# A graph network's attention steps: the first row of logits made in two parts

## The edit

For the first tile of each step the logits of the first two chunks are issued earlier. In step one TensorE makes them before it turns the last tile of features; in step two between the turning of the last selected tile and that tile's scores. They wait for the first eight tiles of QKT only, and ScalarE stages the queries of that first row earlier. The third chunk comes where all three came before. VectorE takes the first row's maximum in two parts and joins them with a small operation. The two groups of banks and the two QS buffers change places between the steps, as the second step's first logits go to banks 3 to 5 (banks 0 to 2 hold the turned tile). One QS buffer is zeroed at the start of the program, and two semaphores for constants become one.

```diff
--- before.py
+++ after.py
@@ -44,10 +44,10 @@
 
 
     sem_names = """
-        const_id0 const_ready x0_in x1_in x3_in scal_in w_in attn_w_in wpart_ready wtot_done
+        const_ready x0_in x1_in x3_in scal_in w_in attn_w_in wpart_ready wtot_done
         w12_done w12_kept sqrt_in sqrt_out link row0_in row1_in deg_done rsum_done l0_product
         l0_scaled l0_half at0_in at1_in p1_product p1_added a_high a_rest a_mid a_low p2_product
-        p2_added p3_product p3_added p4_product p4_added q_a q_b xi_ready xi_turned xi_copied
+        p2_added p3_product p3_added p4_product p4_added logits_part q_a q_b xi_ready xi_turned xi_copied
         sup_done sup_a sup_b sup_c q_ready q_staged logits nmax exp_done pt_turned pt_copied
         att_done ln_stats ln_affine ln_tile pads_ready h3_ready h3_turned h3_copied g0_done g1_done qk_done
         g0_kept g1_kept xa_ready xa_turned xa_copied xu_done xu_kept g2_done qk2_done qk2_kept
@@ -233,6 +233,9 @@
                 body(2 * p + 1, 1, p)
             body(NT - 1, 0, NT // 2)
         return run
+
+    def logits_at(s, i):
+        return (s + i) % 2 * 1536
 
     def two_back(e, sem, t, base=0):
 
@@ -432,15 +435,16 @@
 
         @block.gpsimd
         def _(e):
-            e.memset(ident, 0.0).then_inc(S["const_id0"], 1)
-            e.memset(identb, 0.0).then_inc(S["const_id0"], 1)
-            e.memset(ones, 1.0).then_inc(S["const_id0"], 1)
-            e.memset(far, FAR).then_inc(S["const_id0"], 1)
-            e.wait_ge(S["const_id0"], 3)
+            e.memset(ident, 0.0).then_inc(S["const_ready"], 1)
+            e.memset(identb, 0.0).then_inc(S["const_ready"], 1)
+            e.memset(ones, 1.0).then_inc(S["const_ready"], 1)
+            e.memset(far, FAR).then_inc(S["const_ready"], 1)
+            e.wait_ge(S["const_ready"], 4)
             e.affine_select(out=ident, in_=ident, compare_op=ALU.not_equal, fill=1.0, base=0,
                             pattern=[[-1, P]], channel_multiplier=1).then_inc(S["const_ready"], 1)
             e.affine_select(out=identb, in_=identb, compare_op=ALU.not_equal, fill=1.0, base=0,
                             pattern=[[-1, P]], channel_multiplier=1).then_inc(S["const_ready"], 1)
+            e.memset(QS[1][0:ATTN, :], 0.0).then_inc(S["pads_ready"], 1)
             e.wait_ge(S["beta_in"], 16)
             for t in range(NT):
                 e.wait_ge(S["h3_ready"], t + 1)
@@ -448,7 +452,7 @@
             e.wait_ge(S["ln_tile"], 2 * NT)
             for b in range(2):
                 e.memset(PT[b][:, N:NP], 0.0).then_inc(S["pads_ready"], 1)
-                e.memset(QS[b][0:ATTN, :], 0.0).then_inc(S["pads_ready"], 1)
+            e.memset(QS[0][0:ATTN, :], 0.0).then_inc(S["pads_ready"], 1)
 
             ops = [0]
 
@@ -540,6 +544,13 @@
                     split_mid(SPLIT_AT.index(t))
             copy_xi(NT - 1)
 
+            def stage_q(s, i):
+
+                t = LOGIT_ROWS[i]
+                if NT * s + i >= 2:
+                    e.wait_ge(S["logits"], NT * s + i - 1)
+                e.activation(QS[(s + i + 1) % 2][ATTN:, :], QKT[0:ATTN, t * P:(t + 1) * P], ACT.Copy).then_inc(S["q_staged"], 1)
+
             def keep_turned(t):
                 e.wait_ge(S["h3_turned"], t + 1)
                 e.activation(F[3][:, t, :], bank(2 + t % 2), ACT.Copy).then_inc(S["h3_copied"], 1)
@@ -560,25 +571,20 @@
                     keep_turned(t - 1)
                 if t >= 2:
                     keep_qk(t - 2)
+                if t == NT - 2:
+                    e.wait_ge(S["qk_kept"], LOGIT_ROWS[0] + 1)
+                    stage_q(0, 0)
             keep_turned(NT - 1)
             keep_qk(NT - 2)
             keep_qk(NT - 1)
             e.wait_ge(S["qk_kept"], NT)
 
-            def stage_q(s, i):
-
-                t = LOGIT_ROWS[i]
-                if NT * s + i >= 2:
-                    e.wait_ge(S["logits"], NT * s + i - 1)
-                e.activation(QS[i % 2][ATTN:, :], QKT[0:ATTN, t * P:(t + 1) * P], ACT.Copy).then_inc(S["q_staged"], 1)
-
             def softmax(s):
-                stage_q(s, 0)
                 for i, t in enumerate(LOGIT_ROWS):
                     if i < NT - 1:
                         stage_q(s, i + 1)
                     e.wait_ge(S["nmax"], NT * s + i + 1)
-                    at_ = i % 2 * 1536
+                    at_ = logits_at(s, i)
                     e.activation(E[:, t, :], ps[:, at_:at_ + N], ACT.Exp, bias=nmax[:, t:t + 1], accum_out=Zs[:, t:t + 1]).then_inc(S["exp_done"], 1)
 
             def above(s, g, j):
@@ -742,6 +748,7 @@
             scale_p(9)
             scores(8)
             turned_late(9)
+            stage_q(1, 0)
             scale_p(10)
             scores(9)
             turned_late(10)
@@ -1126,9 +1133,17 @@
                     split_low(t + 3)
 
             def row_max(s, i):
-                t = LOGIT_ROWS[i]
+                t, at_ = LOGIT_ROWS[i], logits_at(s, i)
                 e.wait_ge(S["logits"], NT * s + i + 1)
-                e.tensor_reduce(out=nmax[:, t:t + 1], in_=ps[:, i % 2 * 1536:i % 2 * 1536 + N], op=ALU.max, axis=AX_X, negate=True).then_inc(S["nmax"], 1)
+                e.tensor_reduce(out=nmax[:, t:t + 1], in_=ps[:, at_:at_ + N], op=ALU.max, axis=AX_X, negate=True).then_inc(S["nmax"], 1)
+
+            def first_row_max(s):
+                t, at_ = LOGIT_ROWS[0], logits_at(s, 0)
+                for c, (a, z, sem, n) in enumerate(((0, CHUNKS[1][1], "logits_part", s + 1), (CHUNKS[2][0], N, "logits", NT * s + 1))):
+                    e.wait_ge(S[sem], n)
+                    mark(e.tensor_reduce(out=small[:, 10 + c:11 + c], in_=ps[:, at_ + a:at_ + z], op=ALU.max, axis=AX_X, negate=True))
+                e.wait_ge(S["link"], chain[0])
+                e.tensor_tensor(out=nmax[:, t:t + 1], in0=small[:, 10:11], in1=small[:, 11:12], op=ALU.min).then_inc(S["nmax"], 1)
 
             passes, mids = [0], [0]
 
@@ -1287,7 +1302,8 @@
             FINISH_Y = {6: at_6, 7: at_7, 8: at_8, 9: at_9}
             for s, add_p in enumerate((add_p3, add_p4)):
                 link(e.memset(mid[:, OWN_COLUMNS], 0.5))
-                for i in range(ROWS_AT_START):
+                first_row_max(s)
+                for i in range(1, ROWS_AT_START):
                     row_max(s, i)
                 for r in range(ROUNDS):
                     if r == 2:
@@ -1473,8 +1489,7 @@
                     last.then_inc(S[f"{name}_product"], 1)
                 return body
 
-            e.wait_ge(S["const_id0"], 3)
-            e.wait_ge(S["const_ready"], 2)
+            e.wait_ge(S["const_ready"], 6)
             e.wait_ge(S["attn_w_in"], 48)
             for c in range(DC):
                 last = e.matmul(bank(7)[:, c * ATTN:(c + 1) * ATTN], w1t[:, c * P:(c + 1) * P], w2, start=True, stop=True)
@@ -1582,20 +1597,39 @@
                     turn_h3(t - 1)
                 if t >= 2:
                     project_h3(t - 2)
+            def logits_of(s, i, c):
+                a, z = CHUNKS[c]
+                at_ = logits_at(s, i)
+                return e.matmul(ps[:, at_ + a:at_ + z], QS[(s + i + 1) % 2], QKT[:, a:z], start=True, stop=True)
+
+            def first_logits(s):
+                e.wait_ge(S["q_staged"], NT * s + 1)
+                if s:
+                    e.wait_ge(S["exp_done"], NT)
+                    e.wait_ge(S["pick3"], NT)
+                    e.wait_ge(S["qk2_kept"], CHUNKS[1][1] // P)
+                else:
+                    e.wait_ge(S["qk_kept"], CHUNKS[1][1] // P)
+                logits_of(s, 0, 0)
+                logits_of(s, 0, 1).then_inc(S["logits_part"], 1)
+
+            def logits(s):
+                logits_of(s, 0, 2).then_inc(S["logits"], 1)
+                for i in range(1, NT):
+                    e.wait_ge(S["q_staged"], NT * s + i + 1)
+                    if NT * s + i >= 2:
+                        e.wait_ge(S["exp_done"], NT * s + i - 1)
+                    for c in range(len(CHUNKS)):
+                        last = logits_of(s, i, c)
+                    last.then_inc(S["logits"], 1)
+
+            e.wait_ge(S["pads_ready"], 1)
+            first_logits(0)
             turn_h3(NT - 1)
             project_h3(NT - 2)
             project_h3(NT - 1)
             e.wait_ge(S["qk_kept"], NT)
             e.wait_ge(S["pads_ready"], 4)
-
-            def logits(s):
-                for i in range(NT):
-                    e.wait_ge(S["q_staged"], NT * s + i + 1)
-                    if NT * s + i >= 2:
-                        e.wait_ge(S["exp_done"], NT * s + i - 1)
-                    for a, z in CHUNKS:
-                        last = e.matmul(ps[:, i % 2 * 1536 + a:i % 2 * 1536 + z], QS[i % 2], QKT[:, a:z], start=True, stop=True)
-                    last.then_inc(S["logits"], 1)
 
             def turn_pt(n, b):
 
@@ -1739,6 +1773,8 @@
                 late_scores(t)
                 if t < NT - 1:
                     turn_pt(t + 1, (t + 1) % 2)
+                if t == NT - 2:
```

(1 more changed line is left out.)

## The program it belongs to

```python
def layer(X, S, W1, W2, W3, U1_0, U1_1, U2_0, U2_1, gamma, beta):   # the third of four layers
    def adj_from_feats(Xa):
        logits = (Xa @ W1) @ W2 @ (Xa @ W3).T
        probs = softmax(logits, axis=1)
        # keep the largest entries of each row, as many as reach a sum of 0.9, and normalise again
        order = argsort(-logits, axis=1)
        vals = take_along_axis(logits, order, axis=1)
        csum = cumsum(softmax(vals, axis=1), axis=1)
        keep = arange(n)[None, :] < (sum(csum < 0.9, axis=1) + 1)[:, None]
        return softmax(scatter(where(keep, vals, -inf), order), axis=1)

    R = (S + eye(n)) / sum(S + eye(n), axis=1)
    Z, Xf, Xa = 0, X, X
    for s in range(2):
        A = adj_from_feats(Xa)
        Xf = R @ Xf
        Xa = A @ Xa
        Z = Z + (Xf @ U1s[s] + Xa @ U2s[s])
    return layernorm(X + Z) * gamma + beta

# x is 1354 x 512, adj 1354 x 1354, all f32; four layers, each x = x + layer(relu(layernorm(x)), adj):
# a product of three matrices; a 4-bit quantised graph convolution; the layer above;
# graph attention with 8 heads and an MLP of four levels
```

## Where the time went without the edit

| | before |
|---|---|
| time, median of 3 runs | 1675.99 us (1674.46 to 1677.91) |
| the profiled execution: its time, its span | 1677.55 us, 1675.2 us |
| TensorE (PE) busy, share of the span | 1388.2 us, 83% |
| VectorE (DVE) | 1430.3 us, 85% |
| ScalarE (ACT) | 1110.4 us, 66% |
| GpSimd (POOL) | 666.7 us, 40% |
| chain that ended last, by engine | PE 41%, DVE 24%, issue 15%, POOL 12%, ACT 8% |

### One profiled run, no edit

The page is one execution under the profiler, slowest core; times in us unless marked ns, Lnnn a source line. Parts: engine busy times, 40 slices in busy tenths (PEclk is TensorE's granted clock), DMA queues, the critical chain, the costliest instruction groups (busy, mean ns, idle before and its releaser), DMA issues.

```text
span 1675.2 us, 13547 instructions
## 1 busy us (share of the span) xinstructions
PE 1388.2 (83%) x4001; PEld 673.8 (40%) x4001; DVE 1430.3 (85%) x2116; ACT 1110.4 (66%) x1751; POOL 666.7 (40%) x489
## 2 busy tenths in 40 slices
PE   6999999976999960677799999889899006998998
PEld 3444444542444430354344444444464003444443
DVE  6654666579999999996999999998979999898973
ACT  3301215348999999974799999999737005778762
POOL 0000002204656666520356665554000007999950
PEclk9999999998999985798899999889989557999999
DMA  7702232010012100000201111210406111121201
GB/s 289 267 0 69 104 120 87 18 69 1 0 35 69 52 1 0 1 0 1 85 1 35 36 51 35 83 77 18 138 36 206 36 65 61 40 74 60 67 22 66
DMA packets 30032, 103.69 MB, mean 62 GB/s; under 512 B 4961, under 2 KB 5857, under 8 KB 29833
## 3 DMA queue, kind: packets, MB, share of 16 engines
q1 hardware_dynamic: 29960, 102.86, 17.6%
HBM read 96.99 MB, written 5.86 MB: 61 GB/s over the span
## 4 chain that ended last, share of the span: by engine, by line
PE 41%; DVE 24%; issue 15%; POOL 12%; ACT 8%; DMA 0%; SPq 0%; ACTq 0%; DVEq 0%; POOLq 0%
PE ps L1461 12%; POOL arena L485 11%; DVE arena L1341 8%; PE ps L1488 5%; PE ps L1708 4%; DVE arena L1144 4%; PE ps L1535 4%; PE ps L1557 3%; DVE ps L1144 3%; PE ps L1765 2%; PE ps L1505 2%; DVE ps L1257 2%; PE ps L1806 2%; ACT arena L602 1%; ACT arena L594 1%
## 5 line engine op out<-in xcount | busy, mean ns | idle before, releaser
L1461 PE MATMUL ps<-arena 128*128 128x512 f32 x858 | 377.7, 596 | 13.0 <-ACT arena L672 11.7
L1144 DVE SCALAR_TENSOR_TENSOR arena<-arena 128x1354 bf16<-128x1354 f32 x182 | 294.8, 1622 | 0.6
L471 POOL TENSOR_SCALAR arena<-arena 128x1 f32<-128x1 f32 x192 | 180.7, 941 | 262.5 <-ACT arena L594 261.0
L594 ACT ACTIVATE arena<-arena 128x1354 bf16<-128x1354 f32 x192 | 273.5, 1424 | 9.7 <-POOL arena L465 3.7
L602 ACT ACTIVATE arena<-arena 128x1354 bf16<-128x1354 f32 x192 | 270.8, 1410 | 0.0
L485 POOL TENSOR_TENSOR arena<-arena 128x1354 f32<-128x1354 f32 x68 | 219.7, 3269 | 94.0 <-DVE arena L1424 94.0
L1144 DVE SCALAR_TENSOR_TENSOR ps<-arena 128x1354 f32<-128x1354 f32 x154 | 251.2, 1631 | 0.8 <-DVE arena L1159 0.3
L1461 PEld LDWEIGHTS ps<-arena 128*128 128x128 f32 x858 | 163.3, 191 | 215.4 <-issue 199.0
L472 POOL TENSOR_SCALAR arena<-arena 128x1 f32<-128x1 f32 x192 | 238.3, 1241 | 18.6
L1806 PE MATMUL ps<-arena 128*128 128x512 f32 x528 | 209.1, 555 | 18.4 <-ACT arena L886 11.4
L1557 PE MATMUL ps<-arena 128*128 128x512 f32 (+2 forms) x568 | 188.3, 483 | 17.4 <-ACT arena L680 12.8
(11 more groups left out here) (198 smaller groups left out, 1819.1 us busy)
## 6 DMA issues: line engine op xcount, KB each, us to landing
arena<-adjT_blocks SPq DMA_DIRECT2D x44, 704.0 KB, 4.1
arena<-score_rows SPq DMA_DIRECT2D x23, 677.0 KB, 4.2
arena<-adj_rows SPq DMA_DIRECT2D x22, 704.0 KB, 4.2
arena<-adjT_rows SPq DMA_DIRECT2D x22, 704.0 KB, 5.5
arena<-L_gnn_U SPq DMA_DIRECT2D x4, 1024.0 KB, 9.1
x_spill<-arena SPq DMA_DIRECT2D x1, 2816.0 KB, 9.1
arena<-x_spill SPq DMA_DIRECT2D x1, 2816.0 KB, 10.8
arena<-x SPq DMA_DIRECT2D x1, 2048.0 KB, 10.9
```

The source lines that it names most:

```text
L471: step(e.tensor_scalar(ge[:, c], signs[:, c], float(N), mid[:, c], ALU.add, ALU.mult))
L594: e.activation(ACT_SCRATCH[0], E[:, t, :], ACT.Sign, bias=mid[:, t:t + 1], accum_out=signs[:, t:t + 1]).then_inc(S["act_sum"], 1)
L1144: e.scalar_tensor_tensor(out=scratch, in0=E[:, t, :], scalar=mid[:, t:t + 1], in1=E[:, t, :], op0=ALU.is_gt, op1=ALU.mult, accum_out=Fm[:, ...
L1461: last = e.matmul(acc, lhs[:, k, :], rhs[:, k, :], start=(k == 0), stop=(k == NT - 1 and not last_open))
```

## Timing with the edit

New time over old: 0.9952, so close to no change.

The changed kernel takes 1668.43 us (median of 6 runs, 1668.01 to 1669.53), beside 1676.72 us for the kernel before in the same comparison: the ratio is 0.9952, 95% interval 0.9942 to 0.9962, so 8.3 us less by the medians and 6.4 to 9.7 us by the interval.

A forecast was written before the change was run, and what follows sets the result against it. The prediction took a short serial chain at each attention step's start as the bound, with VectorE the limit soon after. Gains of 2.7 and 2.4 us summed to 5.1 us: 1675.99 - 5.1 = 1670.9 us, range 1668.5 to 1674.5.

The forecast's parts named there:

- Two of three chunks and most of the maximum leave the chain: Start of each attention step, last key tile through logits and maximum to exponential: third maximum 2.7 and 2.4 us sooner.
- behind VectorE alone: Row two's maximum, step one: gains about 2.2 us, less than the first exponential's 2.8 us, as only VectorE delays it.
- Everything behind moves forward by what the chain gives, and no more: Search and all after it: VectorE soon limits without a gap, so the time given back, 5.1 us, moves everything forward.
- The early chunks fit into TensorE's gaps: Before the last tile: 1.81 us fits 2.63 us idle in step one; step two's 1.43 us gap delays scores up to 0.4 us.
- The rival, that a late wait of the early chunks would hold up the last tile: TensorE's queue, ahead of the last turning: holds the chain up 1 to 2 us in a step, 1678 us; no separate chance.
- The other rival, that waits behind the search swallow part of the shift: Behind the search: other waits absorb part of the shift, giving 1673 to 1675 us; milder, no separate chance given.

## Afterwards

### Why the prediction was right in its direction and short in its size

The kernel became 8.3 us faster (1676.72 to 1668.43 us, ratio 0.9952, interval 0.9942 to 0.9962); 5.1 us had been forecast.

- **Two of three chunks and most of the maximum leave the chain: right, and about the size forecast.** The forecast was 2.7 us in step one and 2.4 us in step two. Measured with TensorE at the same clock, the way from the last addition of the layer before to the third row maximum fell from 15.91 to 13.05 us in step one, 2.86 us. In step two, from the last selected row's scan to the third maximum, it fell from 24.56 to 21.91 us, 2.65 us, but here the clock was not the same: other traces have 25.5 and 25.7 us with the old order and 20.2 to 23.0 us with the new one, so the size of this term rests on the times. With the change in step one only the kernel took 1673.89 us, 2.5 us less than before by the ratio; with the change in step two only 1674.21 us, 2.7 us less. The main cause of the measured outcome is this shorter chain: 5.2 to 5.5 of 8.3 us. One reading in it was wrong: the second row's maximum does not wait "behind VectorE alone", but had waited 0.63 us for TensorE before and waited 1.58 us for it after; the third maximum, by which the sum goes, came without a wait.
- **Everything behind moves forward by what the chain gives, and no more: this step failed.** It rested on "VectorE is the limit, alternating maxima and halvings without a gap", and the sum put nothing for what lies behind. The instructions there are the same, but VectorE has gaps among them, at two additions that wait for TensorE: 1.03 and 4.08 us before, none and 2.70 us after. So the way from step two's third maximum to the last scan fell from 432.80 to 430.28 us. TensorE's rows in it were faster: a product behind 8.56 us of idle TensorE took 11.17 instead of 12.42 us, a small product of weights 3.63 instead of 4.43 us, and the turning behind it 1.42 instead of 2.61 us. The granted clock over 18 us around that idle time was 0.81 instead of 0.72. A delay showed that this is the missing term: with 0.8 us of useless work on VectorE in step two, and both chains as short as in the changed kernel, it took 1672.50 us, 3.8 us more than the 1668.70 us of the changed kernel without it, run beside it. The product, the weights, VectorE's two idle times and the way were back near the values of before, at 12.49, 4.61, 1.36 and 3.88, and 433.07 us. So the sum lacked a term of about 2.5 us that stands in no chain of the kernel before: 5.5 + 2.5 = 8.0 us.
- **The early chunks fit into TensorE's gaps: right in step one, mis-sized in step two.** In step one they took 1.88 us (forecast 1.81 us) of a gap of 2.63 us and delayed nothing. In step two they were to make the late scores start up to 0.4 us later in a gap of 1.43 us; at a granted clock of 0.62 they took 2.96 us, and the late scores began 2.59 us behind the turning instead of 1.43 us, so 1.16 us later. The late scores then ran in 2.62 instead of 4.11 us, at granted clock 1.00, which made up for it and was not in the forecast. In the trace with the change in step two only, both ran fast (1.88 and 2.62 us) and the late scores began 1.55 us behind the turning, 0.12 us later than before.
- **A gain that the two traces suggest and the runs do not bear out.** In the profiled execution before, the last turning and projections of step one ran at granted clock 0.60 and the projections took 3.51 us; in the changed kernel 1.00 and 2.04 us. It looks as if the early chunks had kept TensorE awake, 1.5 us. But with the change in step two only, where step one is as before, the projections also took 2.04 us after the same idle time of 2.63 us. And with the early chunks of step one made in the gap and then made again in the old place, so that no chain is shorter, the kernel took 1676.23 us beside 1676.76 us, no difference that can be told. The slow projections belong to some executions of the old order, not to all, and the runs do not say how often.
- **The rival, that a late wait of the early chunks would hold up the last tile: did not happen.** The turning of the last tile came 0.91 us after the early chunks in step one, released by ScalarE as before; in step two it was the clock and no wait that made the late scores later. The other rival, that waits behind the search swallow part of the shift, did not happen in the changed kernel either; the ways behind gave time back.

The page "TensorE: Matmul & The Clock Gate" of the Trainium skill says, in Part 1 on the clock gate, that one and the same kernel shows different numbers of slow matmuls from run to run, and that this ramp costs less than 1% of a typical kernel's span. The traces agree with the first: the early chunks of step two took 2.96 us in one trace of the changed kernel and 3.54 us in another, and the same 16 projection records of an unchanged step one took 3.51 us in one execution and 2.04 us in two others. The 2.5 us found here are 0.15% of the span; the low clock as a whole is more, as the granted clock over all of the profiled execution before was 0.916.

What stays open: why the moments into which this change puts the work are the good ones in nearly all of its runs (1668.0 to 1669.5 us in the first six and in five of a second six; the sixth took 1673.77 us and has no trace). The reverse did not work: a useless delay of 2.2 us in the kernel before, chosen to reach the good moments, gave a way of 430.94 us behind step two in one trace, but two slow rows of logits in front of it, and cost 3.3 us (1680.25 beside 1676.94 us). The same kernel with a slightly other amount of work in front may land in the bad moments, as the changed kernel with its delay of 0.8 us did.

### What to carry to other kernels

Where a chain at the start of a stage ends in a full set of inputs, look for the parts of its product that need only the early ones, and for a gap of the producing engine ahead of the last input; cost both from rows, as with each step changed alone 2.5 and 2.7 us came out near the 2.7 and 2.4 us forecast. Before you call an engine the limit of a stage, look through all of the stage for rows in which it waits: two waits of VectorE, 1.03 and 4.08 us, lay in a search that was taken to have none. Do not credit or charge a change of some microseconds with every microsecond that it moves: in a kernel whose TensorE goes idle several times, the low-clock stretches behind the change can add or take 2.5 us on their own, and two traces alone will show that as if it were the change's work. A small useless delay in the changed kernel is a cheap test of it, and the parts of the change run one by one are another.

### What the runs showed of the hardware that was not expected

- A delay of 0.8 us on VectorE in step two cost 3.8 us (1668.70 to 1672.50 us). In its trace the way behind step two was 433.07 us, 2.4 and 2.8 us more than in the two traces without it: TensorE's granted clock came back later behind an idle time of 8.56 us (0.72 instead of 0.81 over 18 us), and VectorE waited for TensorE's results 1.36 and 3.88 us instead of none and 2.70 or 2.96 us.
- An idle time of 3.34 us on TensorE was followed by two rows of logits in 6.51 us instead of 4.78 us, in the kernel before with a delay of 2.2 us on VectorE; an idle time of 2.63 us was followed by slow projections in one execution (3.51 us) and by fast ones in others (2.04 us).
